# A graph kernel's edge MLP: edge one-hots moved to the end of VectorE's visit, and three constant bf16 matmuls added to each visit of TensorE

## The edit

VectorE's `hots` is split in two. The one-hots by node of visit v+1 stay first; the one-hots by edge of visit v+1 now come after `add(v)` and `collect(v-1)`. TensorE gets `keep_clock`: matmuls of a 128x512 view of a bf16 tile of ones, written to a part of PSUM bank 7 that nothing reads; 24 of them after the first product, and 3 in each visit between `products(v+1)` and `total(v)`. They wait for nothing but their turn.

```diff
--- before.py
+++ after.py
@@ -977,11 +977,14 @@
             eng.nop(nofuse=True).then_inc(s_tab, 1)
             eng.wait_ge(s_clear, 1)
 
-            def hots(v, word):
-                b, c = v % KB, column_of(word)
+            def by_node(v):
+                b = v % KB
                 eng.wait_ge(s_km[b], 32 * (v // KB + 1))
                 eng.tensor_scalar(kmat[b][0:MW, :], kmat[b][0:MW, :].bitcast(I32), node[:, 0:1], tile_v[0:MW, v:v + 1],
                                   ALU.subtract, ALU.is_equal).then_inc(s_ht, 1)
+
+            def by_edge(v, word):
+                c = column_of(word)
                 if v >= 2:
                     eng.wait_ge(s_tot, v - 1)
                 for k in range(PAIR):
@@ -1007,16 +1010,19 @@
                 eng.tensor_tensor(r, r, SUM[v % 2], ALU.add).then_inc(s_r, 1)
 
             words = visits_of(eng, 0, 8)
-            hots(0, words[0])
+            by_node(0)
+            by_edge(0, words[0])
             for v in range(VISITS):
                 if v % 8 == 6 and v + 2 < VISITS:
                     words = {k: words[k] for k in words if k >= v - 1}
                     words.update(visits_of(eng, v + 2, 8))
                 if v + 1 < VISITS:
-                    hots(v + 1, words[v + 1])
+                    by_node(v + 1)
                 add(v, words[v])
                 if v:
                     collect(v - 1, words[v - 1])
+                if v + 1 < VISITS:
+                    by_edge(v + 1, words[v + 1])
             collect(VISITS - 1, words[VISITS - 1])
 
         @block.scalar
@@ -1087,13 +1093,21 @@
                                      start=k == 0, stop=k == PAIR - 1)
                 ins.then_inc(s_tot, 1)
 
+            def keep_clock(times=3):
+
+
+                for _ in range(times):
+                    eng.matmul(ps[0:EW, 7, :], one16, one16.unsqueeze(1).to_broadcast([TP, 4, EW]), start=True, stop=True)
+
             words = visits_of(eng, 0, 8)
             products(0, words[0])
+            keep_clock(24)
             for v in range(VISITS):
                 if v % 8 == 7 and v + 1 < VISITS:
                     words = visits_of(eng, v + 1, 8)
                 if v + 1 < VISITS:
                     products(v + 1, words[v + 1])
+                keep_clock()
                 total(v)
```

## What the kernel has to compute

```python
# x: (3125, 128); src, dst: (53125,); edge_features: (53125, 64); all float32
row, col = edge_index                     # src, dst
msg_in = concat([x[row], x[col], edge_features], axis=1)
h = relu(msg_in @ W1.T + b1)              # (53125, 128)
messages = h @ W2.T + b2
agg = segment_sum(messages, col, num_segments=3125)
upd_in = concat([x, agg], axis=1)
out = relu(upd_in @ U1.T + c1) @ U2.T + c2
```

## The kernel as it stood

| What | Value |
|---|---|
| time, median of 3 runs | 3163.74 us (3162.93 to 3164.66) |
| the profiled execution's own time | 3167.22 us |
| its span in the profile | 3165.5 us |
| mean granted TensorE clock, whole span | 0.718 of full speed |
| first product of the visits, last matmul of the visits | about 811 us and 1560 us from the start |
| TensorE busy, whole span | 2539.5 us (80%) |
| VectorE busy, whole span | 1709.8 us (54%) |
| GpSimd's gathers of this loop (L924) | 416 of 947 ns each |
| L1075 | 1024 matmul instructions, 4 per visit |
| L1086 | 1024 matmul instructions, 4 per visit |

### One profiled run, no edit

How to read it: one execution, slowest core, us unless ns; L and a number is a source line. 1 busy time by engine, 2 the same in 40 slices (tenths; PEclk the granted TensorE clock), 3 DMA queues, 4 the chain that set the end, 5 groups by cost and what they waited for, 6 DMA issues and landing times. The chain is left out here.

```text
span 3165.5 us, 49218 instructions
## 1 busy us (share of the span) xinstructions
PE 2539.5 (80%) x9732; PEld 1562.5 (49%) x9733; DVE 1709.8 (54%) x5128; ACT 866.2 (27%) x2011; POOL 1351.8 (43%) x1326
## 2 busy tenths in 40 slices
PE   3577588987667777677779988996998599999997
PEld 1233344554566666666445444543544455555555
DVE  7999622223544544454342573366257466666665
ACT  1233232222111111111111112113111266666663
POOL 2100000000455555555327735771775177666661
PEclk9999877776555555555579998998999755555556
DMA  0000000002333333322201101110111322222220
GB/s 8 3 0 0 22 0 0 0 0 46 96 83 81 83 83 83 81 83 82 73 26 17 18 9 12 17 16 5 17 18 13 112 64 61 57 58 58 57 58 31
DMA packets 198946, 129.02 MB, mean 41 GB/s; under 512 B 137259, under 2 KB 182107, under 8 KB 197746
## 3 DMA queue, kind: packets, MB, share of 16 engines
q0 software_dynamic: 40224, 60.17, 8.4%
q1 hardware_dynamic: 152745, 59.97, 7.7%
q10 hardware_dynamic: 5803, 7.08, 0.8%
HBM read 107.59 MB, written 13.34 MB: 38 GB/s over the span
## 5 line engine op out<-in xcount | busy, mean ns | idle before, releaser
L1526 PE MATMUL ps<-adj,small 125*128 (+1 forms) x3150 | 631.5, 357 | 0.0
L1251 POOL DMA_INDIRECT edge_rows<-pay,small x425 | 513.6, 1208 | 129.2 <-issue 127.1
L924 POOL DMA_INDIRECT work<-p_rows,small x416 | 394.0, 947 | 355.5 <-DVE work L999 263.1
L1700 POOL DMA_INDIRECT adj<-h_rows,adj x416 | 396.1, 952 | 186.7 <-issue 100.6
L1086 PE MATMUL ps<-small,work 128*128 128x64 f32 x1024 | 277.9, 427 | 221.1 <-issue 217.4
L1526 PEld LDWEIGHTS ps<-adj,small 125*128 125x128 bf16 x3150 | 311.0, 99 | 275.3 <-issue 12.6
L1086 PEld LDWEIGHTS ps<-small,work 128*128 128x128 f32 x1024 | 237.2, 322 | 288.9 <-DVE small L988 176.8
L988 DVE TENSOR_SCALAR small<-work 128x64 f32<-128x64 f32 x512 | 147.1, 328 | 343.9 <-PE ps L1086 343.2
L1075 PE MATMUL ps<-work 128*128 x1024 | 300.4, 449 | 13.7 <-DVE work L983 13.7
L1871 PEld LDWEIGHTS ps<-adj 128*128 128x128 f32 x928 | 214.8, 322 | 154.1 <-issue 98.1
L1033 ACT ACTIVATE work<-work 128x256 f32<-128x256 f32 x256 | 106.7, 417 | 664.4 <-DVE work L999 664.4
(11 more groups left out here) (309 smaller groups left out, 3261.5 us busy)
## 6 DMA issues: line engine op xcount, KB each, us to landing
work<-dst_all SPq DMA_DIRECT2D x256, 64.0 KB
work<-edge_attr SPq DMA_DIRECT2D x256, 64.0 KB
edge_rows<-pay,small POOLq DMA_INDIRECT x425, 2.7
work<-p_rows,small POOLq DMA_INDIRECT x416
adj<-h_rows,adj POOLq DMA_INDIRECT x416
adj<-adj SPq DMA_DIRECT2D x232, 24.0 KB
pay<-edge_pay SPq DMA_DIRECT2D x106, 46.9 KB
work<-x_kept SPq DMA_DIRECT2D x2, 1562.5 KB, 6.5
```

The source lines that it names most:

```text
L924: eng.indirect_dma_start(gathered[:, at:at + D], None, p_rows[:, :], bass.IndirectOffsetOnAxis(ap=src_i[:, c:c + 1], axis=0)).then_inc(s_g ...
L1251: eng.indirect_dma_start(edge_rows[:, :], bass.IndirectOffsetOnAxis(ap=place[:, k:k + 1], axis=0), pay[:, k * ROW:(k + 1) * ROW], None).th ...
L1526: ins = eng.matmul(ps[:, j, 0:cw], parts[k][:, i * D:(i + 1) * D], cols, start=first and i == 0, stop=last and i == 2, skip_group_check=True)
L1700: eng.indirect_dma_start(gathered[:, at:at + D], None, h_rows[:, :], bass.IndirectOffsetOnAxis(ap=row3_i[:, c, DST_C:DST_C + 1], axis=0)). ...
```

## Expected

The prediction took a loop through four engines to bound the visits, then GpSimd's gathers: 538 us plus 8 against 749, about 200 us less, with 15 taken back: 2980 us, range 2945 to 3075.

## Measured

The edit saved 6.9% of the run time.

The changed kernel takes 2947.14 us (median of 4 runs, 2945.86 to 2949.82) against 3164.2 us for the kernel before: a ratio of 0.9312, 95% interval 0.9296 to 0.9329, or 217 us less. The profiled execution's own time is 2946.71 us and its span 2945.0 us, against 3167.22 and 3165.5 us before. The mean granted clock over the span is 0.821 (0.718 before).

A forecast was written before the change was run, and what follows sets the result against it.

The forecast's parts named there:

- The loop: In the visits: sum, edge one-hots 0.59 us, add 0.42, relu, next sum 1.09; claimed to bound a visit at 2.92 us.
- GpSimd as the next bound: In the visits after the reorder: 416 gathers at 1.25 us, 520 us, or 2.03 us a visit.
- TensorE's time at half clock: In the visits: 1.17 + 1.09 us plus 1.3 us for three added matmuls, 3.6 us a visit, worse than before.
- The 3340 us named for that case: Whole kernel if the clock stays at half: TensorE's 3.6 us bounds each visit, 180 us more; slower was given 0.15.
- The rise of the clock: TensorE in the visits: expected since at half clock it would never be idle; dense stretches had 0.93 and 0.97.
- The 15 us put back for stretches at half clock: In the visits: 15 us of the gain taken back, as the clock may fall back for some stretches.
- the 8 us for the 24 first matmuls: Added matmuls after the first product: 8 us added to the 538 us of the visits.
- the pace of 2.1 us a visit: Pace claimed for the 256 visits: 538 us in all, against 749 us before.

## Looking back

### Why the prediction was right in time and wrong about the clock

**The main cause.** Moving the edge one-hots behind the add and the collect took them off a loop between a sum and the next sum. That alone, with no matmul added, took the kernel from 3165.9 to 2946.0 us, as much as the 217 us that the whole change brought. The new pace is that of GpSimd's gathers of rows: with half of them left out (their rows stale) the changed kernel fell by another 73 us to 2874.1 us, while the kernel before, with half of them left out, stayed at 3161.9 us.

**The loop: right.** The prediction read a loop of sum, edge one-hots (0.59 us), add (0.42 us), relu and next sum, 2.92 us long, from a wait of 1.42 us that ended with TensorE's sum. With the added matmuls but the old order, VectorE's edge one-hots still waited 190.5 us for the sums between 830 and 1320 us, and the kernel took 3095.0 us.

**GpSimd as the next bound: right, and its term was within 5 us.** The prediction had 416 gathers at 0.94 + 0.31 us, 520 us in all, or 2.03 us a visit. The visits took 525 us, 2.05 us each, with 80 or 81 gathers in each 100 us.

**TensorE's time at half clock: wrong.** The prediction said that at half clock TensorE needs 1.17 + 1.09 us for product and sum (3.6 us with the added matmuls), so that the rise of the clock was a condition of the gain. It added up durations that overlap. TensorE's starts at half clock are 0.215 us apart on the mean for matmuls whose median duration is 0.421 us; product and sum together took 1.72 us where nothing else held them back (new order, no added matmul, half of the gathers). That is below GpSimd's 2.03 us, so the new order needed no higher clock: alone it had 0.50 to 0.56 through the visits, with the added matmuls 0.97 to 1.00, and the times were 2946.0 and 2947.1 us. The trace of before had the hint. It shows this sum,

```profile
1290.91 1.09 PE L1086 MATMUL ps<-small,work 128*128 128x64 f32 x4 [1.20 <-issue]
```

and the next product starts at 1291.79 us, 0.88 us later and before the sum's bar ends. Its weight loads were busy for 60.83 us in a stretch of 34.25 visits, or 1.78 us a visit.

The Trainium skill, in TensorE: Matmul & The Clock Gate, section Back-to-back issue gap, says of the gap between the issues of successive matmuls, and not of one matmul's latency, "This is what matters for sustained throughput." The trace agrees: 0.215 us from start to start against bars of 0.421 us.

The rise was needed only to pay for the added matmuls themselves. With product, sum and added matmuls back to back at half clock and the old order a visit took 2.99 us, not 3.6 us, and so did one visit of the changed kernel itself where its clock had fallen (sums at 1322.67 and 1325.66 us). That is still above GpSimd's 2.03 us: with a clock that stayed low, the three matmuls would have taken the new order's gain away. The 3340 us named for that case was too high a price, by the same error. At 2.99 us 256 visits take only 0.07 x 256 = 18 us more than at the 2.92 us of before, an estimate from these two paces, not measured.

**The rise of the clock: it came, but not for the reason given.** The prediction expected it because TensorE would never be idle, and because the clock had been 0.93 and 0.97 in two stretches where TensorE was dense. The same trace of before has a later stage as dense and at half clock:

```profile
2900.00:3000.00 100.00, 99.42 (x277) 57.97 (x278) 68.66 (x240) 61.66 (x158) 67.47 (x71) 0.50 0.22 58
```

And with the new order, no added matmul and half of the gathers, TensorE was busy for 97.13 of 100 us at 0.50, while with the added matmuls in the new order it was busy for 87 to 90 of 100 us and had 0.97 to 1.00. With only the 24 matmuls ahead of the visits it was 0.50 to 0.53 from 850 us on. So the rise came with the three bf16 matmuls in each visit, not with a dense TensorE. The changed kernel needed the rise to pay for these matmuls, and that it came although the reason given for it does not hold was luck.

**The sizes: too careful.** The 15 us put back for stretches at half clock, the 8 us for the 24 first matmuls (they cost GpSimd one wait of 3.22 us in place of its usual 0.30 us) and the pace of 2.1 us a visit were each too much. The terms of the sum for the visits were 538 + 8 + 15 = 561 us; they took 525 us, 36 us less. The visits also started 2.7 us earlier, and 5 us were given back behind them (below). That makes 34 us, against 33 us between 2980 and 2947 us. Two small things nearly cancel in this: the sum comes to 2976 us before rounding, and the profiled execution of the kernel before was 3 us above its median.

**What was given back.** The visits ended 225.7 us earlier (last sum at 1332.6 instead of 1558.3 us), but the span is only 220.5 us shorter. The next stage's first DMA follows the last collect's start by 5.8 us (1333.13 to 1338.91 us), where it was 0.5 us before (1559.04 to 1559.55 us). The last gather starts 11.5 us ahead of that DMA. In all six kernels with the new order or the added matmuls this distance is 11.3 to 12.0 us, while the last collect is 0.9 to 5.8 us ahead. In the kernel before, with all and with half of its gathers, the distance is 12.8 and 14.0 us, and the DMA follows the last collect by 0.5 us. So the next stage begins 0.5 us after the last collect or some 11.5 us after the last gather's start, whichever is later, and in the changed kernel it is GpSimd that is last. What takes these 11.5 us was not tested.

### What to carry to other kernels

Before a kernel is made to raise TensorE's clock, measure what TensorE needs at the low clock from start to start in a dense stretch, not from the sum of its bars, and compare it with the next bound. Where a loop runs through several engines, a step that waits for the loop's tail can often be moved one visit ahead by its place in the engine's own order; here the order did all, and the matmuls nothing. What is added to raise a clock has to be paid for wherever the clock falls back: with the added matmuls a visit at half clock took 2.99 us, without them 1.72 us. When a change has two parts, time each alone: the granted clock rose from 0.50 to 1.00 and looked like the cause.

### What the runs showed of the hardware

- A granted clock at twice the rate was worth nothing measurable in this loop (2946.0 us at 0.50 to 0.56, 2947.1 us at 0.97 to 1.00), as the gathers on GpSimd took 1.25 us each at either.
- The float32 matmuls alone did not hold the clock even where TensorE was busy for 97% of a stretch: from 1000 to 1100 us of the new order with no added matmul and half of the gathers, 97.13 us busy, it was 0.50 throughout. But they were not always at half clock: the same kernel had 0.74 from 830 to 900 us, with TensorE busy for 61.10 of 70 us, and the kernel before had 0.93 from 780 to 800 us in a stage of nearly only float32 matmuls. What set these apart was not found. With three bf16 matmuls of 512 columns in each visit, TensorE busy for 87% of a stretch was granted 1.00. So the share of busy time alone did not tell the clock.
- With the old order and the added matmuls the clock went back and forth between 1.00 and 0.50 in stretches of 5 to 15 us, with idle times of 0.66 and 1.02 us before the sums of the last visits at 1.00. The Trainium skill, in TensorE: Matmul & The Clock Gate, section HAM oscillation — how this bites in real kernels, tells of such a fall and rise in a loop where TensorE waits for a DMA between its bursts of matmuls. The trace agrees that the clock goes down and up; here TensorE waited for the loop of engines, and its pauses were 0.66 and 1.02 us. The advice there is to keep TensorE busy so that it stays at the high clock; in this kernel that brought no time once the order was right, and 71 us in the old order.
- GpSimd's indirect gathers followed each other every 1.25 us (0.94 us and 0.30 us of issue) wherever nothing made them wait, at either clock of TensorE and in the old order as in the new; by this pace 416 of them take 520 us.
